# Spreading softmax reciprocals over head rows with 32-row instead of 128-row selector matmuls

**Profile.** One profiled execution on the slowest core, in us unless ns is written; L12 is line 12 of the kernel. 1 busy time (PEld: TensorE's weight loads), 2 busy tenths in 40 slices (PEclk: granted clock), 3 DMA queues, 4 the chain that ended last, 5 costly groups with the idle time before them and its releaser, 6 DMA issues.

```text
span 2872.6 us, 61852 instructions
## 1 busy us (share of the span) xinstructions
PE 2745.2 (96%) x23508; PEld 2279.8 (79%) x23508; DVE 1732.0 (60%) x3584; ACT 1548.3 (54%) x2703; POOL 687.1 (24%) x759
## 2 busy tenths in 40 slices
PE   7999999995899999999999999999999999999998
PEld 6999999993577777777777777777777777777876
DVE  2444444434676776766766667667566666666642
ACT  3444444432456565665566656655566556556553
POOL 3433434321112212222222122222111111111111
PEclk8999999996899999999999999999999999999998
DMA  5122222104434444344464443554546535444421
GB/s 162 45 79 80 70 70 70 40 9 132 95 82 116 100 103 122 94 107 124 106 145 97 98 118 93 112 117 93 128 102 136 115 85 112 103 94 105 103 69 38
DMA packets 276950, 277.90 MB, mean 97 GB/s; under 512 B 90352, under 2 KB 206432, under 8 KB 276656
## 3 DMA queue, kind: packets, MB, share of 16 engines
q1 hardware_dynamic: 264752, 251.26, 36.8%
q10 hardware_dynamic: 11904, 22.68, 2.6%
HBM read 99.03 MB, written 29.56 MB: 45 GB/s over the span
## 4 chain that ended last, share of the span: by engine, by line
PE 64%; DVE 7%; issue 3%; ACT 2%; DMA 1%; SPq 0%; POOL 0%; POOLq 0%; DVEq 0%; ACTq 0%
PE gbank L3183 12%; PE obank L3028 10%; PE gbank L3028 7%; PE obank L3035 6%; PE score L3093 4%; PE obank L3113 4%; DVE m_a L2477 4%; PE obank L3159 3%; PE score L3079 3%; PE score L3142 2%; DVE x_a L2439 2%; PE gbank L3128 2%; PE obank L3128 2%; PE gbank L3019 2%; PE gbank L3043 2%
## 5 line engine op out<-in xcount | busy, mean ns | idle before, releaser
L1971 ACT ACTIVATE p_f<-score 128x1024 f32<-128x1024 f32 (+1 forms) x576 | 567.8, 1021 | 293.7 <-PE score L3093 264.6
L2477 DVE TENSOR_REDUCE m_a<-score 128x4 f32<-128x1024 f32 x384 | 459.9, 1219 | 159.0 <-PE score L3079 158.8
L3183 PE MATMUL gbank<-w,h_c 128*128 128x256 f32 x1536 | 387.9, 392 | 1.9 <-ACT h_c L1988 1.9
L3183 PEld LDWEIGHTS gbank<-w,h_c 128*128 128x128 f32 x1536 | 279.2, 191 | 44.9 <-ACT h_c L1988 2.3
L1150 PE MATMUL m_ps<-m_comb,m_w 128*128 128x256 f32 x2304 | 295.4, 284 | 1.5 <-PEq L254 1.5
L1150 PEld LDWEIGHTS m_ps<-m_comb,m_w 128*128 128x128 f32 x2304 | 279.9, 188 | 5.0 <-issue 3.6
L2487 DVE TENSOR_REDUCE m_b<-gbank 128x4 f32<-128x308 f32 x192 | 92.1, 480 | 265.1 <-PE gbank L3128 241.6
L823 ACT ACTIVATE m_hf<-m_ps,tab 128x256 f32<-128x256 f32 x192 | 80.7, 471 | 246.8 <-PE m_ps L1150 246.8
L1848 POOL TENSOR_TENSOR o_gated<-w_o,gate_a 128x512 f32<-128x512 f32 x48 | 62.3, 1298 | 591.0 <-PE obank L3035 591.0
L765 POOL TENSOR_TENSOR m_hhl<-m_hf,m_hhl 128x512 fp32r<-128x512 f32 x96 | 125.3, 1306 | 318.6 <-DVE m_hhl L989 318.6
L3113 PE MATMUL obank<-p_f,v_s 128*20 128x256 f32 x3072 | 199.9, 390 | 0.6 <-ACT p_f L1971 0.4
(11 more groups left out here) (287 smaller groups left out, 5446.0 us busy)
## 6 DMA issues: line engine op xcount, KB each, us to landing
q_cat<-q_hl SPq DMA_DIRECT2D x288, 128.0 KB, 3.7
k_cat<-k_hl SPq DMA_DIRECT2D x288, 128.0 KB, 4.0
qc_cat<-qc_hl SPq DMA_DIRECT2D x288, 128.0 KB, 3.1
split_L<-m_cut SPq DMA_DIRECT2D x24, 512.0 KB, 5.7
x_a<-x_after_L SPq DMA_DIRECT2D x48, 256.0 KB, 2.7
x_b<-x_after_L SPq DMA_DIRECT2D x48, 256.0 KB, 4.4
kc_cat<-kc_hl SPq DMA_DIRECT2D x288, 39.0 KB, 1.9
x_after_L<-y_c SPq DMA_DIRECT2D x32, 256.0 KB, 2.4
```

The source lines that it names most:

```text
L1971: e.activation(p_f[i % 4][0:n, :], score[i % 2].ap[0:n, :, :].rearrange("p h n -> p (h n)"), ACT.Exp, scale=SCALE).then_inc(ex.sem, 1)
L2477: e.tensor_reduce(m_a[:, :, i::NPAIR].rearrange("p t h -> p h t"), score[i % 2].ap[:, :, :].rearrange("p h (t k) -> p h t k", t=TT), AX.X, ...
L3183: mm = e.matmul(B_DOWN.ap[:, tt, :], h_c[:, k, tt * P:(tt + 1) * P], weights_of(d)["w2"][:, k, :], start=(k == 0), stop=(k == MC - 1))
```

**Starting point.**

- median of 3 runs: 2873.35 us (2869.96 to 2874.42)
- the profiled execution: 2874.42 us, span 2872.6 us
- mean granted TensorE clock: 0.974
- busy: TensorE matmul / weight load: 2745.2 us (96%) / 2279.8 us (79%)
- busy: VectorE / ScalarE / GpSimd: 1732.0 (60%) / 1548.3 (54%) / 687.1 us (24%)
- selector matmuls (L3066): 96 for each attention, median 283 ns (self) and 280 ns (cross), each with a weight load of 189 ns
- set-up on GpSimd, once: memsets of `rcat_a` and `rcat_b` at 656.2 and 656.4 us, about 0.32 us each; two selects of about 0.5 us from 657.2 us; `sel` is written at 661.1 us and first used at 721.2 us

**Computes.**

```python
attn_w = softmax(einsum('bhqd,bhkd->bhqk', q, k) * scale, axis=-1)
attn_out = einsum('bhqk,bhkd->bhqd', attn_w, v)
x = x + gate * (attn_out @ W_proj + b_proj)          # self-attention
c_attn_w = softmax(einsum('bhqd,bhsd->bhqs', q_c, k_c) * scale, axis=-1)
x = x + einsum('bhqs,bhsd->bhqd', c_attn_w, v_c) @ W_cproj + b_cproj
h = gelu(x_norm2 @ W_mlp1 + b_mlp1) @ W_mlp2 + b_mlp2
```

**Patch.** The two zero-padded [128, 256] tiles become one tile of 64 rows: rows 0 to 31 for self-attention, 32 to 63 for cross-attention. The selector shrinks to 64 rows, with the same pattern four times instead of twice, so that both halves have their own copy. The matmuls contract over 32 rows, at row 0 or at row 32. The zeroing of the `rcat` tiles and its semaphore go. The reserve of SBUF for DMA descriptors goes back from 1024 bytes to the default size, which moves the addresses of the tiles.

```diff
-        rcat_a, rcat_b, sel = sb("rcat_a", [P, NT], F32R), sb("rcat_b", [P, NT], F32R), sb("sel", [P, CC, P], F32R)
+        rcat, sel = sb("rcat", [64, NT], F32R), sb("sel", [64, CC, P], F32R)
+        rcat_a, rcat_b = rcat[0:32, :], rcat[32:64, :]
...
-                else:
-                    e.wait_ge(s_none, 1)
...
-            e.memset(rcat_a[:, :].bitcast(F32), 0.0)
-            e.memset(rcat_b[:, :].bitcast(F32), 0.0).then_inc(s_none, 1)
             picked = p_f[0][0:64, 0:2 * P].rearrange("s (c b d) -> s c b d", c=CC, b=8)
-            e.memset(p_f[0][:, 0:2 * P], 0.0).then_inc(s_sel, 1)
-            for h in range(2):
+            e.memset(p_f[0][0:64, 0:2 * P], 0.0).then_inc(s_sel, 1)
+            for h in range(4):
...
-            def recips_spread(u, bank, rcat, sent, on, done):
+            def recips_spread(u, bank, at, sent, on, done):
...
-                    mm = e.matmul(bank.ap[:, i, :], sel[:, i, :], rcat[:, :], start=True, stop=True)
+                    mm = e.matmul(bank.ap[:, i, :], sel[at:at + 32, i, :], rcat[at:at + 32, :], start=True, stop=True)
...
-                    recips_spread(a, B_RA, rcat_a, S["A_rec"], S["A_on"], S["A_rb"])
+                    recips_spread(a, B_RA, 0, S["A_rec"], S["A_on"], S["A_rb"])
...
-                    recips_spread(b, B_RB, rcat_b, S["B_rec"], S["B_on"], S["B_rb"])
+                    recips_spread(b, B_RB, 32, S["B_rec"], S["B_on"], S["B_rb"])
...
-    nc = bacc.Bacc("TRN2", target_bir_lowering=False, num_devices=1, dynamic_dma_scratch_size=1024)
+    nc = bacc.Bacc("TRN2", target_bir_lowering=False, num_devices=1)
```

More of the change, by code:

```diff
@@ L1362, in blocks @@
         B_UP, B_RA, B_RB, B_KMT, B_DOWN, B_KP = (g0, o0, g0, o1), g1, g0, g0, g1, (g0, o1)
-        s_one, s_ones, s_sel, s_none = (nc.alloc_semaphore(k) for k in ("b_zeros", "b_ones", "b_sel", "b_none"))
+        s_one, s_ones, s_sel = (nc.alloc_semaphore(k) for k in ("b_zeros", "b_ones", "b_sel"))
         S = signals(nc, "b",
@@ L2657, in selection_out @@
             def selection_out():
-                e.wait_ge(s_sel, 3)
-                e.tensor_copy(sel[:, :, :].rearrange("s c m -> s (c m)"), p_f[0][:, 0:2 * P]).then_inc(s_sel, 1)
+                e.wait_ge(s_sel, 5)
+                e.tensor_copy(sel[:, :, :].rearrange("s c m -> s (c m)"), p_f[0][0:64, 0:2 * P]).then_inc(s_sel, 1)
             e.wait_ge(s_w[1], 16 * n_w[1])
@@ L3057, in max_rows @@
                 mm.then_inc(done.sem, 1)
-            def recips_spread(u, bank, rcat, sent, on, done):
+            def recips_spread(u, bank, at, sent, on, done):
                 e.wait_ge(*sent.at(u))
                 if u == 0:
-                    e.wait_ge(s_sel, 4)
+                    e.wait_ge(s_sel, 6)
                 turn(bank, on, u)
                 for i in range(CC):
-                    mm = e.matmul(bank.ap[:, i, :], sel[:, i, :], rcat[:, :], start=True, stop=True)
+                    mm = e.matmul(bank.ap[:, i, :], sel[at:at + 32, i, :], rcat[at:at + 32, :], start=True, stop=True)
                 mm.then_inc(done.sem, 1)
```

**Effect.** Run time went up by 0.63%.

The changed kernel takes 2890.65 us (median of 6 runs, 2888.12 to 2894.04) against 2872.20 us of the kernel before on the same chip (6 runs, 2867.02 to 2877.76): 18.45 us slower, ratio 1.0063 with a 95% interval of 1.0052 to 1.0075. The prediction forecast 2881 us, 7.65 us above the 2873.35 us that it started from, with slower as the likeliest outcome; the time lies above its range.

What follows compares the result with a forecast made beforehand. TensorE was taken to bound the kernel. Seams of 8.6 us (cross) plus 0 to 4.8 us (self) sum to 8.6 to 13.4 us, less perhaps a quarter absorbed by idle time, giving 2881 us; range 2869 to 2889 us.

Steps and rivals of the forecast that it cites:

- TensorE sets the end, and fewer rows make no matmul shorter: Whole kernel: TensorE bounds it, busy 2745.2 of 2872.6 us; the 192 selector matmuls still stream 256 columns each.
- A cost where the height changes between neighbours: Cross-attention pair: seamless between full-height matmuls, it gets both seams with 32-row pairs, 0.18 us x 48 = 8.6 us.
- The price of a seam: On TensorE, going over to part-height matmuls costs 0.08 us, coming back to full height 0.10 us.
- One or two seams at the self-attention pair, behind 48-row matmuls: Self-attention pair: its one seam stays one (no cost) or becomes two (0.10 x 48 = 4.8 us).
- Idle time of TensorE takes up a quarter: On TensorE, part of its 127 us of idle time takes up perhaps a quarter of the added 8.6 to 13.4 us.

**Why the prediction had the direction right and the size wrong.**

The main cause: the change adds three changes of height between neighbouring matmuls (seams) to each of 48 units (one batch element in one layer), and each costs TensorE 0.19 us. A pair is the two selector matmuls of one attention; heights count in classes of 128, 64 (which holds 48 and 50 rows) and 32 rows. From one unit to the next TensorE needed 43.93 us before and 44.49 us after, with the same matmuls and columns. With only the cross-attention pair, between 128-row matmuls, over 32 rows (two new seams) the kernel needed 44.32 us per unit and ran 0.54% slower; with only the self-attention pair (one) 44.11 us and 0.22% slower; the whole change ran 0.63% slower, 2890.65 against 2872.20 us.

- **TensorE sets the end, and fewer rows make no matmul shorter: right.** TensorE was busy for 96% of the span, before and after, and its busy time grew by 17.8 us. The Trainium skill, "TensorE: Matmul & The Clock Gate", section "Why this matters for your kernels", says that a single matmul with K=32 (over 32 rows) takes as long as one with K=128; this trace agrees for a matmul that has its weights (shortest duration 274 ns over 32 rows, 279 ns over 128), but the median duration rose from 280 and 283 ns to 365 ns, as the recorded duration now holds a wait, and the cross-attention pair takes 0.43 us of TensorE's sequence instead of 0.24 us.
- **A cost where the height changes between neighbours: right as a mechanism.** The first load of the pair started 0.12 us ahead of its matmul before and together with it after. With both pairs over 64 rows the self pair, which stands behind 48-row matmuls, cost nothing, and the cross pair between 128-row matmuls cost 0.38 us. So it is the change of class that costs, not the small height. The Trainium skill, "TensorEngine Tiling (Array Packing)", section "Tiling Modes", says: "Changing tiling mode (not just tile) drains the TensorE". The traces agree that a change of height costs time, and set 0.19 us on it around matmuls of 256 columns; that it is a drain the traces don't show by themselves, only that the load starts together with its matmul.
- **The price of a seam was taken at half of what it is. This is the step that failed.** I read 0.08 us for going to part-height matmuls (twelve matmuls took 1.52 us where others took 1.44) and 0.10 us for coming back (a pair took 0.34 us instead of 0.24), and summed 0.18 us for both together. But each of these is one half of a different seam. A seam has two parts, on both sides of the first matmul behind it: this matmul starts about 0.1 us late (it and its load start together, 0.21 us behind the last matmul ahead, instead of 0.12 us), and the one after it starts 0.1 us late again (0.22 us behind the first instead of 0.12 us), which fits a first matmul that has to wait for its own weight load. In the changed kernel the four parts at the cross place are 0.09, 0.10, 0.09 and 0.10 us. So a way in and a way out cost 0.38 us, not 0.18, and the cross place 0.38 x 48 = 18.2 us, not 8.6 us.
- **One or two seams at the self-attention pair, behind 48-row matmuls: left open by me, and it is two.** From 48 to 32 rows is a seam like from 48 to 128. The place got one more, 0.19 x 48 = 9.1 us; I had allowed 0 to 4.8 us. Both places together come to 27.3 us, where my sum had 8.6 to 13.4 us.
- **Idle time of TensorE takes up a quarter: wrong.** TensorE idled for 127.4 us before and for 127.6 us after. The two waits that come about once per unit were 24.7 and 19.3 us before and 24.7 and 19.6 us after. They start later with everything ahead of them, so a delay of TensorE passes through. That the measured 18 us are about a third less than the seams add up to looks like such a share, but comes from elsewhere, as the next point says.
- **What hid part of it.** 0.56 us x 47 distances are 26 us, but the runs show 18 us. In the two traces, 40 distances with the pipeline full took 16.6 us more: 22.4 us for the seams, less 5.8 us at the passages from one layer to the next. The filling of the pipeline took 4.7 us more and its emptying 3.2 us less. The largest single part lies at the passage from the second to the third transformer layer: the kernel before had a mean granted clock of 0.83 over 39.3 us there, the changed one 1.00 over 33.6 us. TensorE had waited for a DMA there in both, 2.00 and 1.84 us. Such stretches at half clock come and go from one kernel to the next: with the cross-attention pair alone over 32 rows both layer passages of the profiled execution ran at full clock and the kernel took 13.9 us more than before, with both pairs over 64 rows neither did and it took 18.5 us more, though both need the same time per unit (44.32 and 44.31 us). Over all runs the mean granted clock was 0.976 before (16 runs) and 0.980 after (11 runs). Whether the change itself brings fewer half-speed stretches stays open: with the SBUF reserve for DMA descriptors put back to 1024 bytes it was 0.978, with the cross pair alone over 32 rows 0.976, and the seams do not order them. Without this part, which is luck for the prediction, the miss would have been larger.

**What to carry to other kernels.**

A small-height matmul between full-height ones is not free: count the changes of height class (128, 64, 32 rows) in TensorE's order, at 0.19 us each here, and put matmuls of one class side by side (a 64-row pair right behind 48-row matmuls cost nothing), or pad them with zeros to their neighbours' class. The kernel before, with its 96 rows of zeros, was the faster form. When a cost is read off an existing trace, look on both sides of the place: the late start of the first matmul shows in the length of the group ahead, the wait for its weight load in the group that it opens. And compare distances inside a stretch at full clock as well as whole times: here a half-clock stretch at one layer passage was worth 2.5 to 6.5 us, against 18 us for the whole change.

**What the runs showed of the hardware.**

- Two seams around a pair of 256-column matmuls cost 0.38 us. A 16-column matmul of 32 rows put between 128-row ones costs 0.39 us, itself included; over 128 rows it costs 0.11 us, so the seams' own share in the 0.39 us lies between 0.28 and 0.39 us. After the 16-column matmul over 32 rows the next one, of 128 rows, started 0.20 us later; after the same matmul over 128 rows, 0.03 us later.
- 48 rows and 64 rows are one class: no seam between them (the 64-row pair started 0.57 us behind the 48-row group, a 128-row or 32-row pair 0.66 us). 50 rows belong to it too: in the changed kernel a 48-row matmul started 0.57 us behind a group of eight 50-row ones (2085.76 and 2086.33 us), a 128-row matmul 0.67 us (2078.72 and 2079.39 us). 48 and 32 rows are two: with the self-attention pair alone over 32 rows its place between 48 and 128 rows cost 0.18 us more than before.
- At the passages between layers TensorE waited 1.28 to 2.00 us for a DMA, and behind the wait the granted clock fell to 0.50 in 7 of 15 cases, over the profiled executions of all eight kernels. The length of the wait did not decide it: it fell behind 1.49 us and stayed at 1.00 behind 1.84 us.
- It made no measurable difference whether the 32-row cross pair lay at rows 32 to 63 (in the change, 0.38 us in its place) or at rows 0 to 31 (0.39 us).
